# Two expert layers: a register load per granule, sends moved past the stage end, and a plain f32 gated product

**Profile.** The page is one execution under the profiler, slowest core; times in us unless marked ns, Lnnn a source line. Parts: engine busy times, 40 slices in busy tenths (PEclk is TensorE's granted clock), DMA queues, the critical chain, the costliest instruction groups (busy, mean ns, idle before and its releaser), DMA issues. The chain is left out here.

```text
span 1302.5 us, 27736 instructions
## 1 busy us (share of the span) xinstructions
PE 1053.2 (81%) x8696; PEld 688.8 (53%) x8696; DVE 811.5 (62%) x2404; ACT 685.7 (53%) x1180; POOL 357.2 (27%) x444
## 2 busy tenths in 40 slices
PE   4756999998999899998487888738778867999576
PEld 3534234333344344333387878725556657999422
DVE  3645988997998798891356666538754333333157
ACT  0551066665666566668366766514434437877131
POOL 3002147700000000000035455601137712667400
PEclk9977599998999899999689999968889998999798
DMA  3684543431113112300455566240032115656141
GB/s 94 198 281 127 152 137 109 118 105 45 43 44 102 43 43 56 88 3 2 138 170 163 165 172 177 75 129 2 1 122 83 62 36 157 175 161 169 35 131 48
DMA packets 155480, 135.39 MB, mean 104 GB/s; under 512 B 27155, under 2 KB 136060, under 8 KB 155354
## 3 DMA queue, kind: packets, MB, share of 16 engines
q1 hardware_dynamic: 142164, 103.89, 28.7%
q0 software_dynamic: 11680, 29.36, 6.7%
q10 hardware_dynamic: 1510, 0.49, 0.2%
HBM read 82.74 MB, written 47.94 MB: 100 GB/s over the span
## 5 line engine op out<-in xcount | busy, mean ns | idle before, releaser
L1005 ACT ACTIVATE probs<-ps 128x1024 f32<-128x1024 f32 (+3 forms) x384 | 290.7, 812 | 195.9 <-PE ps L914 141.2
L1032 DVE CUSTOM_DVE_ANT_0 masked<-ps,strip_q 128x384 bf16<-128x384 f32 (+3 forms) x512 | 232.9, 485 | 30.8 <-PE ps L877 26.8
L877 PE MATMUL ps<-ks,qs 48*128 48x512 bf16 (+3 forms) x768 | 231.8, 350 | 16.1 <-DVE maxima L1032 6.9
L1170 POOL DMA_INDIRECT y_rows<-y,places x156 | 175.8, 1127 | 136.6 <-DVE y L1195 97.0
L1035 DVE TENSOR_REDUCE maxima<-ps 128x1 f32<-128x512 f32 x256 | 176.3, 689 | 23.6 <-PE ps L877 20.8
L930 PE MATMUL ps<-probs,vs 128*32 128x256 f32 (+3 forms) x2048 | 179.7, 426 | 0.3 <-ACT o_sb L995 0.3
L877 PEld LDWEIGHTS ps<-ks,qs 48*128 48x128 bf16 x768 | 64.1, 94 | 186.6 <-DVE maxima L1035 56.6
L904 PE MATMUL ps<-qs,ks 51*128 51x512 bf16 (+3 forms) x768 | 149.9, 337 | 12.7 <-ACT probs L1005 6.4
L666 POOL DMA_INDIRECT x_slots<-XN,slot_of x128 | 125.2, 979 | 60.1 <-issue 37.8
L654 POOL DMA_DIRECT2D x_slots<-blank x6 | 9.1, 1544 | 280.0 <-PE ps L930 135.6
L1966 PE MATMUL ps<-ATT,hid 128*128 x624 | 73.4, 276 | 2.3 <-DVE y L1195 2.1
(11 more groups left out here) (242 smaller groups left out, 1861.8 us busy)
## 6 DMA issues: line engine op xcount, KB each, us to landing
x_slots<-blank POOLq DMA_DIRECT2D x6, 1872.0 KB, 13.3
w<-in_L_ffn_w_dram SPq DMA_DIRECT2D x86, 128.0 KB
xs<-x_slots SPq DMA_DIRECT2D x38, 288.0 KB
wg<-in_L_ffn_wg_dram SPq DMA_DIRECT2D x39, 256.0 KB
u<-in_L_ffn_w_dram SPq DMA_DIRECT2D x39, 256.0 KB
v_padded<-vpad SPq DMA_DIRECT2D x8, 1024.0 KB
vs<-v_padded SPq DMA_DIRECT2D x16, 512.0 KB
picked<-y_rows SPq DMA_DIRECT2D x32, 256.0 KB, 5.3
```

Source lines behind the costliest of these rows:

```text
L877: pe.matmul(ps[:, bank, 0:w], qs[g][rows, a, qb * P:(qb + 1) * P], ks[g][rows, a, kt * TILE:kt * TILE + w], start=True, stop=True).then_in ...
L1005: act.activation(probs[:, s % 2, 2 * pair:2 * pair + 2, 0:w], ps[:, 2 + 2 * (k % 2):4 + 2 * (k % 2), 0:w], ACT.Exp)\
L1032: dve.tensor_tensor_reduce(masked[:, BANKS.index(bank), 0:w], ps[:, bank, 0:w], strip_q[:, TILE - w:], 1.0, NEG, ALU.add, ALU.max, accum_o ...
L1170: pool.indirect_dma_start(y_rows[layer], bass.IndirectOffsetOnAxis(ap=places[:, s % PLACES, j:j + 1], axis=0), y[:, s % 2, j, :], None, bo ...
```

**Timings so far.**

| | before |
|---|---|
| time, median of 3 (lowest to highest) | 1309.97 us (1308.42 to 1311.26) |
| profiled execution: its own time / its span | 1304.62 us / 1302.5 us |
| TensorE busy in the span | 1053.2 us (81%) |
| VectorE / ScalarE / GpSimd busy | 811.5 / 685.7 / 357.2 us |
| mean granted TensorE clock | 0.914 of full speed |

**Reference program.**

```python
x1 = x @ w1[e] + b1[e]                     # 128 -> 256
x2 = x @ w2[e] + b2[e]                     # 128 -> 256
z = x1 * x2
s = silu(z @ wg[e] + bg[e])                # 256 -> 256, the gated product
y = s @ w3[e] + b3[e]                      # 256 -> 128
out = out + probability_of_e * y
```

**Modification.** The expert's number is read once per granule on SyncE's queue and kept for all its loads (six register loads per step become two in the first layer, four become two in the second). The scatters of the last two steps move out of the expert stage into the next stage's block, where SyncE waits for them before it gathers. In the first layer `z` and the gate weights are not split any more: the gated product is one plain f32 product instead of three fp32r ones, `z` has two buffers, and the gate weights' buffer comes free with the product that reads it. VectorE splits the next rows before it adds the bias.

```diff
+        def know_experts(eng, s, experts):
             for g in grans_of(s):
-                e = expert_of(sp, 2 * s + g)
+                experts[s, g] = expert_of(eng, 2 * s + g)
+
+        def load_step_vectors(sp, s, experts, vec, first, per, bias, bias_src, vecs_in, bias_in):
+            for g in grans_of(s):
+                e = experts[s, g]
...
+        LATE = 2
...
+        def send_late_results(pool, layer, sends):
+            for s in range(NSTEP - LATE, NSTEP):
+                send_rows(pool, layer, s, sends.y, sends.places, sends.placed, sends.y_out, sends.sent)
+
+        def results_sent(eng, sends):
+            for s in (NSTEP - 2, NSTEP - 1):
+                all_sent(eng, s, sends.sent)
+
         def send_results(pool, layer, xs, y, places, placed, rows_in, y_out, sent):
...
-                send_rows(pool, layer, s, y, places, placed, y_out, sent)
-            for s in (NSTEP - 2, NSTEP - 1):
-                all_sent(pool, s, sent)
+                if s < NSTEP - LATE:
+                    send_rows(pool, layer, s, y, places, placed, y_out, sent)
...
         def load_weights(...):
             for g in grans_of(s):
-                e = expert_of(sp, 2 * s + g)
+                e = experts[s, g]
...
                 def rows_and_up(s):
+                    know_experts(sp, s, experts)
...
                 def gate(s):
                     if s >= 2:
-                        sp.wait_ge(wg_split, s - 1)
+                        sp.wait_ge(g_ready, FF0 * (s - 1))
                     for g in grans_of(s):
-                        e = expert_of(sp, 2 * s + g)
+                        e = experts[s, g]
...
                 def gated(s):
-                    pe.wait_ge(wg_split, s + 1)
+                    pe.wait_ge(wg_in[s % 2], 16 * granules_in(s))
...
-                                m = split_matmul(pe, ps[:, 4 + go, cols_at(g)],
-                                                 wg_parts[:, s % 2, :, g, f, go * P:(go + 1) * P],
-                                                 z_parts[:, s % 2, :, f, cols_at(g)], f == 0, f == FF0 - 1)
+                                m = pe.matmul(ps[:, 4 + go, cols_at(g)], wg[:, s % 2, g, f, go * P:(go + 1) * P],
+                                              z[:, s % 2, f, cols_at(g)], start=(f == 0), stop=(f == FF0 - 1))
...
             # ScalarE: round_z and round_gate are gone; VectorE: rest_of_product and split_gate are gone
...
                 for s in range(NSTEP):
...
-                    add_bias(dve, s, y, b3, bias_in, y_ready, y_out, sent)
                     if s + 3 < NSTEP:
                         split_rows(s + 3)
+                    add_bias(dve, s, y, b3, bias_in, y_ready, y_out, sent)
...
             @block.sync                       # of the stage after each expert stage
             def _(sp):
+                results_sent(sp, sends0)
                 for t in range(NTILE):
                     load_rows(sp, 0, picked, t, rows_loaded)
...
             @block.gpsimd
             def _(pool):
                 pool.memset(eps_twice[:], EPS * EPS).then_inc(eps_set, 1)
+                send_late_results(pool, 0, sends0)
```

More of the change, by code:

```diff
@@ L1140, in load_step_rows @@
             sp.dma_start(xs[:, s % 2, 0:n], rows).then_inc(rows_in[s % 2], 16)
-        def load_step_vectors(sp, s, vec, first, per, bias, bias_src, vecs_in, bias_in):
+        def know_experts(eng, s, experts):
             for g in grans_of(s):
-                e = expert_of(sp, 2 * s + g)
+                experts[s, g] = expert_of(eng, 2 * s + g)
+        def load_step_vectors(sp, s, experts, vec, first, per, bias, bias_src, vecs_in, bias_in):
+            for g in grans_of(s):
+                e = experts[s, g]
                 sp.dma_start(vec[:, s % RING, g], vecs[:, bass.ds(e * per + first, per)]).then_inc(vecs_in[s % RING], 16)
@@ L1176, in all_sent, with __init__ @@
             eng.wait_ge(sent[s % 2], blocks_sent(s))
+        LATE = 2
+        class Sends:
+            def __init__(self, layer, c):
+                self.y = sb(f"y{layer}", [P, 2, QT, D], F32, c)
+                self.places = sb(f"places{layer}", [P, PLACES, QT], U32, c)
+                self.sent = [sem(f"sent{i}_{layer}") for i in range(2)]
+                self.placed, self.y_out = sem(f"placed_{layer}"), sem(f"y_out_{layer}")
+        def send_late_results(pool, layer, sends):
[4 more added lines that the diff above has]
+                all_sent(eng, s, sends.sent)
         def send_results(pool, layer, xs, y, places, placed, rows_in, y_out, sent):
@@ L1198, in add_bias, with load_weights @@
             m.then_inc(y_out, 1)
-        def load_weights(sp, s, raw, first, srcs, raw_in):
+        def load_weights(sp, s, experts, raw, first, srcs, raw_in):
             for g in grans_of(s):
-                e = expert_of(sp, 2 * s + g)
+                e = experts[s, g]
                 for k, src in enumerate(srcs):
@@ L1221, in rest_of_weights @@
                               ALU.subtract).then_inc(split, 1)
+        late0 = ctx.enter_context(ExitStack())
+        sends0 = Sends(0, late0)
         with phase() as c:
+            y, places, placed, y_out, sent = sends0.y, sends0.places, sends0.placed, sends0.y_out, sends0.sent
             w3 = sb("w3", [P, N_EXP, FF0, D], F32, c)
@@ L1228, in two_layers @@
             xs = sb("xs", [P, 2, QT, DW], F32, c)
-            places = sb("places", [P, PLACES, QT], U32, c)
             w12 = sb("w12", [P, 2, 2, 2, F0], F32, c)
@@ L1232, in two_layers @@
             w12_parts = sb("w12_parts", [P, 2, 2, 2, 2, F0], F32R, c)
-            wg_parts = sb("wg_parts", [P, 2, 2, 2, FF0, F0], F32R, c)
             xt_parts = sb("xt_parts", [P, 2, 2, TILE], F32R, c)
-            z_parts = sb("z_parts", [P, 2, 2, FF0, TILE], F32R, c)
             x1 = sb("x1", [P, FF0, TILE], F32, c)
-            z = sb("z", [P, FF0, TILE], F32, c)
+            z = sb("z", [P, 2, FF0, TILE], F32, c)
             act_out = sb("act_out", [P, 2, FF0, TILE], F32, c)
-            y = sb("y", [P, 2, QT, D], F32, c)
             rows_in = [sem(f"rows_in{i}_c", c) for i in range(2)]
             vecs_in, bias_in = ([sem(f"{n}{i}_c", c) for i in range(RING)] for n in ("vecs_in", "bias_in"))
[L1242 to L1249, removed]
+            w12_in, wg_in = ([sem(f"{n}{i}_c", c) for i in range(2)] for n in ("w12_in", "wg_in"))
+            w12_round, w12_split = sem("w12_round_c", c), sem("w12_split_c", c)
+            (t_ready, xt_round, xt_split, x12_ready, x1_ready, z_ready, g_ready, silu_ready, y_ready) = (
+                sem(f"{n}_c", c) for n in ("t_ready", "xt_round", "xt_split", "x12_ready", "x1_ready", "z_ready",
+                                           "g_ready", "silu_ready", "y_ready"))
             block = c.enter_context(nc.Block())
@@ L1253, in _ @@
             def _(sp):
+                experts = {}
                 def rows_and_up(s):
+                    know_experts(sp, s, experts)
                     if s >= 2:
@@ L1259, in rows_and_up @@
                     load_step_rows(sp, 0, s, xs, rows_in)
-                    load_weights(sp, s, w12, 0, (f0_w1, f0_w2), w12_in)
+                    load_weights(sp, s, experts, w12, 0, (f0_w1, f0_w2), w12_in)
                 def vectors(s):
@@ L1265, in vectors @@
                         sp.wait_ge(y_out, s - RING + 1)
-                    load_step_vectors(sp, s, vec0, 0, PER0, b3, f0_b3, vecs_in, bias_in)
+                    load_step_vectors(sp, s, experts, vec0, 0, PER0, b3, f0_b3, vecs_in, bias_in)
                 def gate(s):
                     if s >= 2:
-                        sp.wait_ge(wg_split, s - 1)
+                        sp.wait_ge(g_ready, FF0 * (s - 1))
                     for g in grans_of(s):
-                        e = expert_of(sp, 2 * s + g)
+                        e = experts[s, g]
                         sp.dma_start(wg[:, s % 2, g], f0_wg[bass.ds(e, 1)].squeeze(0).rearrange("(f p) g -> p f g", p=P))\
@@ L1312, in up @@
                         if s > 0:
-                            pe.wait_ge(z_set, FF0 * (s - 1) + f + 1)
+                            pe.wait_ge(z_ready, FF0 * (s - 1) + f + 1)
                         for k in range(2):
@@ L1379, in first @@
                         m.then_inc(x1_ready, 1)
[L1381 to L1385, removed]
                 def silu(s, go):
@@ L1395, in round_up @@
                     round_weights(act, s, w12, w12_parts, w12_in, 2, w12_round)
-                def round_gate(s):
-                    round_weights(act, s, wg, wg_parts, wg_in, 1, wg_round)
                 round_up(0)
@@ L1404, in _ @@
                 first(0)
-                round_z(0)
                 round_rows(2)
-                round_gate(0)
                 first(1)
                 round_up(2)
-                round_z(1)
                 for s in range(NSTEP):
@@ L1414, in _ @@
                     silu(s, 0)
-                    if s + 1 < NSTEP:
-                        round_gate(s + 1)
```

(34 more changed lines are left out.)

**After the run.** Faster: a run takes 3.5% less time than it did.

| | before | after |
|---|---|---|
| time, median (lowest to highest) | 1310.62 us (1308.42 to 1311.4), 4 runs | 1264.61 us (1262.61 to 1266.65), 4 runs |
| profiled execution: its own time / its span | 1304.62 / 1302.5 us | 1266.65 / 1264.9 us |
| TensorE / VectorE / ScalarE / GpSimd busy | 1053.2 / 811.5 / 685.7 / 357.2 us | 1060.4 / 765.8 / 648.0 / 335.7 us |

The ratio is 0.9652, with a 95% interval from 0.9632 to 0.9672: the kernel became 46 us faster. The forecast was 1283 us, in a range from 1273 to 1296 us.

A forecast was written before the change was run, and what follows sets the result against it. The prediction took SyncE's queue, not TensorE, to bound the first layer's expert steps. Gains of 22 (steps) + 3 + 1 (filling, first and second layer) + 1 (late sends) = 27 us gave 1310 - 27 = 1283 us, range 1273 to 1296 us.

The forecast's parts named there:

- the queue bounds the step: First layer's experts: SyncE's queue, not TensorE, sets the 10.02 us step; about 18 steps save 1.2 us each, 22 us.
- the queue's own share: First layer's experts: with four of six register loads gone, SyncE's queue needs about 7.6 us a step.
- The estimate for the f32 product: First layer's gated product on TensorE: 3.7 us a step plain against 2.9 us split, at most 0.8 us more.
- ScalarE and VectorE have room: First layer's experts: both engines lose 2 to 3 us of work a step, which pays nothing itself.
- the filling of the pipeline: Ahead of the first gated product: fewer register loads gain about 3 us in the first layer, 1 us in the second.
- late sends gain 1 us: Ends of expert stages: first layer's gather starts some 2 us later, second layer gains some 3 us; together 1 us.
- the strongest way to the other side: First layer's f32 product at half the assumed rate: 3.7 us more, 12.5 us a step, about 1350 us; slower 0.04.

**Why the forecast had the direction and missed the size.**

The main cause of the 46 us is that SyncE's queue no longer sets the step of the first layer's experts. The queue lost four of six register loads per step: rows follow rows after 8.55 us instead of 10.02 us. With only the register loads put back the changed kernel took 1294.9 us instead of 1264.6 us, and the stage from the first gated product to the last add took 189.1 us instead of 165.1 us. The second cause is the late sends, the scatters of each stage's last two steps moved behind the barrier: with them alone undone the kernel took 1275.9 us. The plain f32 product, the largest part of the diff, gives nothing: with it alone the kernel took 0.9986 of the time before (0.9966 to 1.0007), and with the split product put back the changed kernel took 1263.4 us.

Point by point:

- Forecast: the queue bounds the step, not TensorE, and 18 steps save 1.2 us each, 22 us. Right. The step was forecast at 8.8 us and is 8.55 us; the queue's own share was forecast at 7.6 us and is 7.3 to 8.3 us; the stretch lost 23.9 us in the trace. The estimate for the f32 product was somewhat too dear: from start to start it takes 3.27 us a step against 2.94 us split, 0.33 us more where 0.8 us was the bound. The Trainium skill says, in "FP8 and Floating Point Precision", TensorE Precision Notes, that true FP32 takes four passes through the array. If an fp32r product is one pass, the ratio would be 4/3 = 1.33, an estimate; the trace shows less, 3.27/2.94 = 1.11. Why it is less stays open: the weight load is busy for 94.9 of 100 us in the split form and for 95.4 in the plain one, and no run separates it from the columns.
- Forecast: ScalarE and VectorE have room, so the 2 to 3 us a step that they lose pay nothing. Right: with the split product back they are busy for 23.2 and 29.5 us more of 100 us, and the stage is 1.9 us shorter.
- Forecast: the filling of the pipeline gains 3 us in the first layer and 1 us in the second. The first is right, 2.7 us; the second was sized too small. The second layer's experts became 3.3 us shorter, and 2.8 us of it went when the register loads were put back. Its steps keep TensorE full later on, but its first ones wait for rows (7.2 us for the second step's before, 4.6 us after), and each of those waits has register loads in it.
- Forecast: late sends gain 1 us, as the gather of the first layer starts 2 us later and the second layer gains 3 us. This step failed. It let the barrier hold only until the last scatter is out, at about 846 us, and took the rest, up to the gather at 855.05 us, as a price that every order of sends pays. It is not: 6.43 us of it is the drain of GpSimd's queue, which began, in the kernel before, only when the last scatter was out and had landed. With two steps' scatters moved out, the drain runs under the last steps, and the next stage begins 3.1 us after the start of the last add instead of 14.4 us. The gather is issued 1.9 us earlier in the first layer instead of 2 us later. Between the two traces the stretches behind the expert stages lose 2.2 + 7.6 = 9.8 us, not 1 us, and with late sends alone undone the same stretches grow by 1.3 + 7.7 = 9.0 us. On the completion of a DMA that GpSimd issues the Trainium skill has, in "DMA: Bandwidth & Descriptors", Anatomy of one DMA — SWDGE (gpsimd) path, a fixed cost of about 2.0 us, mostly the write's receipt. The trace agrees: from the start of the last scatter to the issue of the gather that waits for its landing it is 2.2 us (825.32 to 827.50 us), of which 1.2 us come after the scatter has left GpSimd. That wait is the small part, and the drain of 6.43 us the large one.
- Forecast as the strongest way to the other side: the f32 product runs at half the rate assumed, 1350 us. It did not come: 16 records of 256 columns take 3.27 us, 0.20 us each, where 0.234 us was assumed.

The terms as the trace has them add up to 23.9 + 2.7 + 3.3 + 9.8 = 39.7 us, less 2.1 us in stretches that the change does not touch: 37.6 us against the forecast's 27 us. Of the missing 10.6 us, 8.8 us are the late sends. With these the forecast would have been 1274 us, at the lower edge of its range; with all 10.6 us it would have been 1272 us. The other 8 us, up to the 46 us between the medians, are spread between executions of the same kernels: the profiled one of before was 6.0 us under its median and the profiled one of after 2.0 us over its own, and the kernel before varied from 1302.6 to 1311.4 us over 21 timed runs. Against the 17 later ones, of median 1306.09 us, the difference is 41.5 us. The medians of the single changes fit that: putting the register loads back costs 30.3 us and undoing the late sends 11.3 us, together 41.6 us. Why the four earlier runs of the kernel before were 4.5 us slower than the later ones, by the medians, stays open.

**What to carry to other kernels.**

Where one queue issues all the loads of a stage, add up the queue itself, pauses between issues included: here four repeated register loads of about 0.6 us each made the step 1.5 us longer, and no engine's busy time showed them. Relief for engines with room pays nothing, even if it is most of the code that changes; run it alone before it is given credit. At a barrier, ask what each engine's queue still has to do after its last work: here GpSimd's drain was 6.43 us behind 78 indirect DMAs and 0.54 us behind six. Work that ends in a slow drain is best moved so that the drain begins early, and the moved part is best put where the next stage has something else to do: undone alone, the same move cost 1.3 us at one barrier and 7.7 us at the other.

**What the runs showed of the hardware that was not expected.**

- GpSimd's drain at a barrier grows with the number of indirect DMAs that it issued since the barrier before. Before, behind the 64 scatters into `x_slots`, all landed:

```profile
L193 POOLq DRAIN  x1: 5275/5275/5275, 1047.7 to 1047.7; - x1
```

  After, from 1150 to 1250 us, two drains (ns, least/median/most): that of 9426 ns at 1184.0 us, which waits for scatters still running, and that of 540 ns at 1220.5 us, behind the six late scatters of the second layer:

```profile
L193 POOLq DRAIN  x2: 540/4983/9426, 1184.0 to 1220.5; - x2
```

  In the kernel before the drain at 1252.0 us, behind a stage without a scatter, took 46 ns. Behind 78 scatters into `y_rows` it took 6.43 us, at both barriers of the kernel before and again in the two kernels that had the sends put back. So it is 0.05 us without a scatter and about 0.082 us more for each one, an estimate that fits all four (6, 64 and 78 scatters: 0.54, 5.28 and 6.43 us). The scatters may have landed long before: the six had left GpSimd 18 us ahead of their drain. With 72 of the 78 left in the stage, the drain ended 6.0 us after the last of them had left GpSimd, at both barriers of the changed kernel. At barriers where GpSimd had done other work too (0.43 to 13.8 us) the drain does not follow from the scatters alone. VectorE's drain at the same barrier took 0.46 us and ScalarE's 0.5 us. No run changed the number of scatters on purpose; fewer of them per stage would be the next thing to try.
- A register load from SBUF on SyncE's queue costs about 0.6 us of issue time: the pause ahead of a DMA was 0.77 us with one and 0.19 us without. It shows in no engine's busy time. Two in a row took 1.1 us.
- Eight plain f32 products of 256 columns cost only 1.11 times as much of TensorE's time as the same eight in three fp32r products each (3.27 against 2.94 us, both at a granted clock of 1.00).
